# Adding the rooms to a whole slot of codes in one VectorE instruction instead of one per half

## The chip, the cores and the metric

One Trainium2 chip, one core of it. The engines are named as in the profile: PE (TensorE matmul), PEld (its weight loads), DVE (VectorE), ACT (ScalarE), POOL (GpSimd) and SP (SyncE, which only issues transfers here). The metric is the device time of one execution in microseconds (us); lower is better.

## What is computed

The reference is two graph layers over 4096 nodes with 64 features and a dense 4096 x 4096 adjacency matrix `adj`, most of whose entries are zero. What matters here:

```python
# layer 0
h = relu(layernorm(x))
support = (A > 0) @ h                     # A is adj without its diagonal
x = x + d * gru_cell(support, h) + d * gru_cell(gat(h, A), h)      # d is the diagonal of adj
# layer 1
h = relu(layernorm(x)); s = h @ weight
mask = adj != 0
rank = cumsum(mask, axis=1); deg = rank[:, -1:]
k = minimum(deg, 100); pos = rank - (deg - k)
w = mask * where(pos > 0, 0.5 ** (k - pos), 0)      # the last 100 neighbours, halving from the end
out = x + w @ s + bias
```

## The kernel before

**Tiling.** The matrix is handled as 32 slots of 128 source nodes by 4096 target nodes; a slot has two halves of 2048 columns. The first stage (to about 203 us) streams `adj` from HBM, takes signs on ACT, multiplies on PE for layer 0, and on DVE turns each entry of `signs` into a one-byte code and keeps a running count in `room_t`. `room_t` then holds, for every target node and partition, how many neighbours stand behind it: the room, one byte for each of 4096 columns.

**Codes and weights.** The exponent of a layer 1 weight is code plus room. `code(n)` (line 637) adds the rooms to half n: it takes 2048 bytes of `room_t` and 2048 bytes of `signs` as 1024 uint16 values each, adds them and writes back in place. There are 64 halves. Halves are numbered in the order in which they are used (`order`, `half_at`), 8 to a unit of 4 slots, 8 units. `weigh(n)` then turns a half of codes into bf16 weights: mostly on ACT (line 432), and for n = 3, 7, 11, ... and 61 on DVE (line 647). It waits for the semaphore `coded`, and writes into one of 7 buffers (`places`), so it runs up to 7 halves ahead of PE.

**The second stage** (from about 203 us). For each unit u of 512 nodes there is a chain:

1. PE `cells(u)` multiplies for the GRU gates; ACT `gates(u)` (lines 446, 447) takes sigmoids; DVE `candidates(u)` (lines 688, 691); ACT takes the tanh (line 451); DVE `states(u)` (lines 698, 700, 702; each reads two tiles of SBUF); PE `to_rows(u)` turns the result into rows.
2. DVE `new_rows(u)` (lines 713 to 725) adds to `xs` and takes mean and variance.
3. POOL `norm(u)` makes the layer 1 input: three small instructions for the unit (lines 326, 328, 330), then five 128x128 instructions (lines 338, 341, 343, 346, 348) for the first pair of slots, and the same five for the second pair. All of them read SBUF.
4. PE `decayed(u, i)` multiplies slot i of the unit by its weights: 12 matmuls for each half, 96 for a unit. It waits for `norm` (the first pair for slots 0 and 1, the second for 2 and 3) and for `weigh`.

Every engine runs its instructions in the order in which the code lists them, and waits at semaphores. On PE the order in unit u is `decayed(u, 0)`, `to_rows(u + 1)`, `cells(u + 2)`, then the other three slots. On DVE `code` has no partner to wait for once the rooms are ready, so where it stands is free: its 64 instructions are laid between the steps of the chain, two units ahead of their use. In the loop over u, DVE runs `new_rows(u + 1)`, `weigh`, `candidates(u + 2)`, three codes, `states(u + 2)`, one code, `weigh`, four codes.

All times in this document count from the start of the span.

Of the kernel before, what the change touches and what calls it, by code (L numbers as in the profile page):

```python
# [14 lines left out]
ALU = mybir.AluOpType  # L15
# [7 lines left out]
TW = N // 2  # L23
# [35 lines left out]
def fast_layers(nc, outer, block, run_flag, run, stored, adj, adj_diag, x, WT, a2, wie, wie_neg, whe, win, whn, bie, bhe, bin_, bhn, w1, b1, out):  # L59
    assert MAX_NEIGH + 1 < FLAG - 1  # L60
    with ExitStack() as ctx:
# [62 lines left out]
        room_pairs = room_t[:, :].bitcast(U16)  # L124
        codes = signs[:, :].bitcast(U8)
        pairs = signs[:, :].bitcast(U16)
# [38 lines left out]
        def unit_slots(u):  # L165

            at = u // 2 * 2 * BC + u % 2 * 2
            return at, at + 1, at + BC, at + BC + 1

        order = [s for u in range(UNITS) for s in unit_slots(u)]  # L170

        def half_at(m):

            return order[m // 2] * 2 + m % 2
# [6 lines left out]
        def on_vector(n):  # L181

            return n % 4 == 3 or n == 2 * S - 3

        def weighed_by(n):

            return sum(on_vector(k) == on_vector(n) for k in range(n + 1))
# [173 lines left out]
        def _(act):  # L361
# [57 lines left out]

            def weigh(n):  # L420

                act.wait_ge(coded, n + 1)
                if n >= DEPTH:
                    act.wait_ge(weights_used, n - DEPTH + 1)
                elif n >= 4:

                    act.wait_ge(weighed, weighed_by((0, 0, 0, 0, 1, 2, 5)[n]))
                    if n == 5:
                        act.wait_ge(weighed_v, 1)
                elif n == 2:  # L430
                    act.wait_ge(turned, Q)
                act.activation(places[n % DEPTH], codes[:, half_at(n) * TW:(half_at(n) + 1) * TW], ACT.Relu,  # L432
                               bias=flag_off[:, :], scale=float(UNIT)).then_inc(weighed, 1)
# [33 lines left out]
            weigh(0)  # L467
            gates(0)
            weigh(1)
            candidates(0)  # L470
            weigh(2)
# [26 lines left out]
        def _(dve):  # L498
            seen = {}

            def link(ins, s):

                seen[s.name] = seen.get(s.name, 0) + 1
                ins.then_inc(s, 1)
                dve.wait_ge(s, seen[s.name])
                return seen[s.name]
# [126 lines left out]
            def code(n):  # L633

                v = n % 2
                half = pairs[:, half_at(n) * (TW // 2):(half_at(n) + 1) * (TW // 2)]
                dve.tensor_tensor(half, room_pairs[:, v * (TW // 2):(v + 1) * (TW // 2)], half, ALU.add).then_inc(coded, 1)  # L637

            def weigh(n):


                dve.wait_ge(coded, n + 1)
                if n >= DEPTH:
                    dve.wait_ge(weights_used, n - DEPTH + 1)
                elif n == 3:
                    dve.wait_ge(turned, Q)
                dve.tensor_scalar(places[n % DEPTH].bitcast(U16), codes[:, half_at(n) * TW:(half_at(n) + 1) * TW], float(UNIT),  # L647
                                  -float(UNIT * FLAG), ALU.mult, ALU.add).then_inc(weighed_v, 1)
# [14 lines left out]
            n = link(dve.tensor_scalar(e0, mx, -1.0, NEG_INF, ALU.mult, ALU.add), att)  # L663
# [60 lines left out]
                        dve.wait_ge(gru_v, u * GV + 8 + n + 2 * pair)  # L724
                        dve.bn_aggr(mean_var[:, n, :], moments[:, n, :]).then_inc(gru_v, 1)  # L725

            code(2)
            mix(0)
            code(3)
            code(4)  # L730
            candidates(0)
            code(5)
            mix(1)
            states(0)
            mix(2)
            mix(3)
            code(6)
            code(7)
            weigh(3)
            new_rows(0)  # L740
            code(8)
            code(9)
            candidates(1)
            code(10)
            code(11)
            states(1)
            for n in range(12, 16):
                code(n)
            for u in range(UNITS):
                if u + 1 < UNITS:  # L750
                    new_rows(u + 1)
                    weigh(8 * u + 7)
                if u + 2 < UNITS:
                    candidates(u + 2)
                    for n in range(3):
                        code(8 * u + 16 + n)
                    states(u + 2)
                    code(8 * u + 19)
                if u + 1 < UNITS:
                    weigh(8 * u + 11)  # L760
                if u + 2 < UNITS:
                    for n in range(4, 8):
                        code(8 * u + 16 + n)

                if u == 1:
                    seen[flag_step.name] = 4
                    link(dve.tensor_reduce(excess[:, 0:1], npos, AX_X, ALU.add), flag_step)
                    link(dve.tensor_reduce(excess[:, 1:2], sign_sum[:, :], AX_X, ALU.add), flag_step)
                    link(dve.tensor_tensor(excess[:, 2:3], excess[:, 0:1], excess[:, 1:2], ALU.subtract), flag_step)
                    link(dve.tensor_scalar(has, deg, float(REACH), None, ALU.is_gt), flag_step)  # L770
                    link(dve.tensor_reduce(excess[:, 3:4], has, AX_X, ALU.add), flag_step)
                    link(dve.tensor_tensor(excess[:, 0:1], excess[:, 2:3], excess[:, 3:4], ALU.add), flag_step)
# [1327 lines left out]
```

## Time and profile before

| | before |
|---|---|
| median of 3 runs | 354.91 us (354.76 to 359.27) |
| the profiled execution, its own time | 354.41 us |
| its span in the trace | 352.6 us |
| PE busy | 334.6 us (95%) |
| DVE busy | 264.5 us (75%) |
| ACT busy | 256.7 us (73%) |
| POOL busy | 149.4 us (42%) |
| line 637, the additions of rooms | 64 instructions, 48.1 us |
| share of PE in the chain that ended last | 87% |

The span is what the trace covers; the execution's own time is 1.8 us longer. A row of a timeline gives the start, the duration, the engine, the line, the operation, output<-input, and the shapes; like instructions that follow each other are one row with their number (x2), whose duration runs from the first start to the last end. Two instructions of DVE in a row overlap by about 0.08 us, since the next one is started while the last one drains.

### The profile page before, as it was taken

What the parts mean: (1) busy time and instruction counts of PE and PEld (TensorE: products, weight loads), DVE (VectorE), ACT (ScalarE), POOL (GpSimd) and SP (SyncE); (2) the same over time, 40 slices, a digit from 0 to 9 for tenths busy, and PEclk for the clock granted to TensorE, in tenths of its full rate; (3) what the DMA queues carried; (4) which work ended last, traced back from release to release, by engine and by line L of the source; (5) the groups of instructions that cost most, each with busy time, mean ns of one, the idle gap of its engine ahead of it and who ended that gap; (6) DMA issues with size and microseconds to landing.
All of it is one profiled execution on the core that took longest, in us unless ns stands there. A gap on an engine that the chain in (4) does not pass through costs nothing.

```text
span 352.6 us, 7377 instructions
## 1 busy us (share of the span) xinstructions
PE 334.6 (95%) x2753; PEld 183.5 (52%) x2755; DVE 264.5 (75%) x629; ACT 256.7 (73%) x256; POOL 149.4 (42%) x259
## 2 busy tenths in 40 slices
PE   7999999999999999999999997649999999999995
PEld 5455555555555555555555575325555555555454
DVE  3567677777776776777776856997999999999514
ACT  4767767777677776867685859737988989889900
POOL 5221243234323322432341000095685966967770
PEclk9999999999999999999999999869999999999999
DMA  7999999999999999999997040020010000000003
GB/s 265 399 410 395 361 373 405 375 350 349 347 349 349 357 360 350 341 358 352 343 346 277 0 108 16 2 60 2 1 43 20 2 0 3 2 3 0 2 4 126
DMA packets 13977, 72.29 MB, mean 205 GB/s; under 512 B 2992, under 2 KB 4208, under 8 KB 5744
## 3 DMA queue, kind: packets, MB, share of 16 engines
q1 hardware_dynamic: 13696, 71.69, 56.3%
q8 instruction: 24, 0.39, 0.4%
q14 instruction: 17, 0.14, 0.1%
q10 hardware_dynamic: 240, 0.07, 0.1%
HBM read 68.60 MB, written 1.05 MB: 198 GB/s over the span
## 4 chain that ended last, share of the span: by engine, by line
PE 87%; DVE 3%; ACT 3%; issue 3%; POOL 2%; DMA 1%; SPq 0%; ACTq 0%; DVEq 0%
PE ps L792 87%; DMA tiles<-in_adj 1%; ACT counts L432 1%; DVE signs L637 1%; DVE r_t L700 0%; ACT nn_t L451 0%; DVE r_t L698 0%; ACT L462 0%; POOL rest_f L346 0%; DVE h L647 0%; POOL rs_t L326 0%; POOL rs_t L330 0%; POOL rs_t L328 0%; ACT tiles L438 0%; DVE r_t L702 0%
## 5 line engine op out<-in xcount | busy, mean ns | idle before, releaser
L382 ACT ACTIVATE signs<-tiles 128x2048 fp8e4<-128x2048 f32 x64 | 121.9, 1904 | 44.7 <-DVE tiles L575 37.3
L792 PE MATMUL ps<-tiles,h 128*64 128x512 f32 x512 | 122.1, 592 | 1.4 <-DVE tiles L575 1.4
L792 PEld LDWEIGHTS ps<-tiles,h 128*64 128x64 f32 x512 | 43.1, 137 | 42.9 <-issue 35.6
L792 PE MATMUL ps<-signs,low_b 128*64 128x512 fp8e4 (+1 forms) x364 | 60.8, 379 | 0.0
L792 PE MATMUL ps<-signs,rest_f 128*64 128x512 fp8e4 (+1 forms) x364 | 60.7, 379 | 0.0
L303 POOL TENSOR_TENSOR rest_f<-h 128x64 f32<-128x64 f32 x32 | 15.6, 487 | 100.3 <-PE ps L792 85.3
L524 DVE TENSOR_SCALAR signs<-signs 128x1024 uint16<-128x1024 uint16 x64 | 27.1, 424 | 35.9 <-PE ps L792 35.9
L637 DVE TENSOR_TENSOR signs<-room_t,signs 128x1024 uint16<-128x1024 uint16 x64 | 48.1, 797 | 0.7 <-ACT room_t L418 0.7
L539 DVE TENSOR_TENSOR signs<-room_t,signs 128x1024 uint16<-128x1024 uint16 x64 | 46.1, 720 | 0.0
L432 ACT ACTIVATE signs<-signs,flag_off 128x2048 int16<-128x2048 uint8 x20 | 39.5, 1992 | 5.4 <-PE ps L792 3.4
L792 PE MATMUL ps<-signs,h 128*64 128x512 fp8e4 x256 | 40.1, 379 | 0.1
L792 PEld LDWEIGHTS ps<-signs,h 128*64 128x64 bf16 x256 | 17.8, 110 | 34.2 <-issue 31.8
L432 ACT ACTIVATE counts<-signs,flag_off 128x2048 int16<-128x2048 uint8 x14 | 27.6, 1992 | 7.4 <-PE ps L792 7.4
L326 POOL TENSOR_TENSOR rs_t<-mean_var,consts_t 128x4 f32<-128x4 f32 x8 | 8.3, 1035 | 57.9 <-DVE mean_var L725 57.9
L792 PEld LDWEIGHTS ps<-signs,low_b 128*64 128x64 bf16 x364 | 24.3, 110 | 15.0
L792 PEld LDWEIGHTS ps<-signs,rest_f 128*64 128x64 bf16 x364 | 24.3, 110 | 14.7
L528 DVE TENSOR_SCALAR signs<-signs 128x1024 uint16<-128x1024 uint16 x64 | 29.1, 455 | 0.1
L432 ACT ACTIVATE h<-signs,flag_off 128x2048 int16<-128x2048 uint8 x13 | 25.7, 1991 | 2.1 <-PE ps L792 2.1
L543 DVE TENSOR_SCALAR room_t<-signs 128x1024 uint16<-128x1024 uint16 x64 | 27.1, 424 | 0.1
L792 PE MATMUL ps<-tiles,cell_w 64*64 64x256 f32 x384 | 24.3, 399 | 1.6 <-ACT tiles L438 1.6
L575 DVE TENSOR_TENSOR tiles<-tiles,offdiag 128x128 f32<-128x128 f32 x32 | 9.1, 284 | 17.6 <-DMA tiles<-in_adj 17.6
L792 PE MATMUL ps<-counts,h_f 128*64 128x512 bf16 x76 | 15.5, 401 | 5.7 <-issue 5.7
(135 smaller groups left out, 491.2 us busy)
## 6 DMA issues: line engine op xcount, KB each, us to landing
tiles<-in_adj SPq DMA_DIRECT2D x64, 1024.0 KB, 5.5
tiles<-tiles SPq DMA_DIRECT2D x16, 128.0 KB, 2.3
out<-xs SPq DMA_DIRECT2D x4, 256.0 KB, 2.9
xs<-in_x SPq DMA_DIRECT2D x5, 192.0 KB, 9.4
cell_w<-in_wie SPq DMA_DIRECT2D x2, 48.0 KB, 7.2
cell_w<-in_whe SPq DMA_DIRECT2D x2, 48.0 KB, 7.4
cell_w<-in_whn SPq DMA_DIRECT2D x2, 48.0 KB, 7.9
xs<-in_x SPq DMA_DIRECT2D x1, 64.0 KB, 2.0
```

Of the source, the lines that this page charges most:

```text
L303: pool.tensor_tensor(rest[:, k, :], hs, top, ALU.subtract).then_inc(staged, 1)
L326: pool.tensor_tensor(rs_t[:, :], var, eps_4, ALU.add).then_inc(gru_p, 1)
L382: act.activation(signs[:, it * (2 * N) + u * TW:it * (2 * N) + (u + 1) * TW].bitcast(FP8), tiles[:, u * TW:(u + 1) * TW], ACT.Sign, accum_ ...
L432: act.activation(places[n % DEPTH], codes[:, half_at(n) * TW:(half_at(n) + 1) * TW], ACT.Relu, bias=flag_off[:, :], scale=float(UNIT)).the ...
L524: dve.tensor_scalar(half_of(n), half_of(n), ONE_BITS * 257, None, ALU.bitwise_and).then_inc(stripped, 1)
L528: dve.tensor_scalar(half_of(n), half_of(n), TO_MARK, None, ALU.mult).then_inc(marked, 1)
L539: dve.tensor_tensor(half_of(n), room_of(half), half_of(n), ALU.add).then_inc(lane_coded, 1)
L543: dve.tensor_scalar(room_of(half), half_of(n), (FLAG - 1) * 257, None, ALU.bitwise_and)\
L575: dve.tensor_tensor(tiles[:, own], tiles[:, own], offdiag[:, :], ALU.mult).then_inc(own_step, 1)
L637: dve.tensor_tensor(half, room_pairs[:, v * (TW // 2):(v + 1) * (TW // 2)], half, ALU.add).then_inc(coded, 1)
L792: return pe.matmul(dst, lhsT, rhs, start=start, stop=stop, skip_group_check=True)
```

## The change

From slot 1 of the order on, the two halves of a slot are coded by one instruction, `code_slot(m)`: 2048 uint16 values of `signs` plus all 2048 uint16 values of `room_t`. Halves 0 and 1 stay with `code`. The semaphore `coded` rises once for a slot, so `weigh(n)` on ACT and DVE waits for `coded_by(n)`: n + 1 for halves 0 and 1, else n // 2 + 2.

```diff
+        def coded_by(n):
+            return n + 1 if n < 2 else n // 2 + 2
...
-                act.wait_ge(coded, n + 1)
+                act.wait_ge(coded, coded_by(n))
...
+            def code_slot(m):
+                both_halves = pairs[:, order[m] * TW:(order[m] + 1) * TW]
+                dve.tensor_tensor(both_halves, room_pairs, both_halves, ALU.add).then_inc(coded, 1)
...
-                dve.wait_ge(coded, n + 1)
+                dve.wait_ge(coded, coded_by(n))
...
-            code(2)
             mix(0)
-            code(3)
-            code(4)
+            code_slot(1)
             candidates(0)
-            code(5)
+            code_slot(2)
             mix(1)
...
             new_rows(0)
-            code(8)
-            code(9)
+            code_slot(4)
             candidates(1)
-            code(10)
-            code(11)
+            code_slot(5)
             states(1)
-            for n in range(12, 16):
-                code(n)
+            code_slot(6)
+            code_slot(7)
...
                     candidates(u + 2)
-                    for n in range(3):
-                        code(8 * u + 16 + n)
+                    code_slot(4 * u + 8)
                     states(u + 2)
-                    code(8 * u + 19)
+                    code_slot(4 * u + 9)
...
-                    for n in range(4, 8):
-                        code(8 * u + 16 + n)
+                    code_slot(4 * u + 10)
+                    code_slot(4 * u + 11)
```

In the changed kernel `code` is line 641, 646 is `code_slot`, 656 is `weigh`, 697 and 700 are `candidates`, 707, 709 and 711 are `states`.

DVE before, between `new_rows(0)` (its last row is the first one here) and the end of the codes of unit 1. `room_t` holds the rooms, `signs` the codes, `nn_t` the candidates, `r_t` the new states:

```order
L725 BN_AGGR mean_var<-moments 128x2 x2
L637 TENSOR_TENSOR signs<-room_t,signs 128x1024 x2
L688 SCALAR_TENSOR_TENSOR nn_t<-ps,cell_b,r_t 128x512
L691 TENSOR_TENSOR nn_t<-nn_t,ps 128x512
L637 TENSOR_TENSOR signs<-room_t,signs 128x1024 x2
L698 TENSOR_TENSOR r_t<-tiles,nn_t 128x512
L700 TENSOR_TENSOR r_t<-r_t,z_t 128x512
L702 TENSOR_TENSOR r_t<-r_t,nn_t 128x512
L637 TENSOR_TENSOR signs<-room_t,signs 128x1024 x4
```

The same place after the change:

```order
L734 BN_AGGR mean_var<-moments 128x2 x2
L646 TENSOR_TENSOR signs<-room_t,signs 128x2048
L697 SCALAR_TENSOR_TENSOR nn_t<-ps,cell_b,r_t 128x512
L700 TENSOR_TENSOR nn_t<-nn_t,ps 128x512
L646 TENSOR_TENSOR signs<-room_t,signs 128x2048
L707 TENSOR_TENSOR r_t<-tiles,nn_t 128x512
L709 TENSOR_TENSOR r_t<-r_t,z_t 128x512
L711 TENSOR_TENSOR r_t<-r_t,nn_t 128x512
L646 TENSOR_TENSOR signs<-room_t,signs 128x2048 x2
```

Nothing has changed places here; each pair of 128x1024 rows has become one of 128x2048.

DVE in a unit of the loop, before, from the candidates of unit u + 2 to the start of the next new rows:

```order
L691 TENSOR_TENSOR nn_t<-nn_t,ps 128x512
L637 TENSOR_TENSOR signs<-room_t,signs 128x1024 x3
L698 TENSOR_TENSOR r_t<-tiles,nn_t 128x512
L700 TENSOR_TENSOR r_t<-r_t,z_t 128x512
L702 TENSOR_TENSOR r_t<-r_t,nn_t 128x512
L637 TENSOR_TENSOR signs<-room_t,signs 128x1024
L647 TENSOR_SCALAR signs<-signs 128x2048
L637 TENSOR_TENSOR signs<-room_t,signs 128x1024 x4
```

And after:

```order
L700 TENSOR_TENSOR nn_t<-nn_t,ps 128x512
L646 TENSOR_TENSOR signs<-room_t,signs 128x2048
L707 TENSOR_TENSOR r_t<-tiles,nn_t 128x512
L709 TENSOR_TENSOR r_t<-r_t,z_t 128x512
L711 TENSOR_TENSOR r_t<-r_t,nn_t 128x512
L646 TENSOR_TENSOR signs<-room_t,signs 128x2048
L656 TENSOR_SCALAR signs<-signs 128x2048
L646 TENSOR_TENSOR signs<-room_t,signs 128x2048 x2
```

Here the work of one half has moved: two halves instead of three are coded before the states, and six instead of five behind them.

## Rows read from the trace of the kernel before

**Rows 1.** The page: span, busy time of each engine, the group of line 637.

```profile
span 352.6 us, 7377 instructions
PE 334.6 (95%) x2753; PEld 183.5 (52%) x2755; DVE 264.5 (75%) x629; ACT 256.7 (73%) x256; POOL 149.4 (42%) x259
L637 DVE TENSOR_TENSOR signs<-room_t,signs 128x1024 uint16<-128x1024 uint16 x64 | 48.1, 797 | 0.7 <-ACT room_t L418 0.7
```

**Rows 2.** Busy us by stretches: length, PE, PEld, DVE, ACT, POOL, clock, DMA.

```profile
228.50:234.22 5.72, 0.00 (x0) 0.03 (x1) 5.57 (x9) 3.76 (x5) 5.23 (x9) 0.68 0.00 0
234.22:315.16 80.94, 80.94 (x854) 45.84 (x856) 77.23 (x149) 69.40 (x48) 59.04 (x72) 0.98 0.06 14
```

**Rows 3.** Timeline of DVE, first new rows to states of unit 1.

```profile
226.86 0.42 DVE L715 TENSOR_TENSOR xs<-xs,nn_t 128x256 f32<-128x256 f32 x1
...
228.26 1.26 DVE L637 TENSOR_TENSOR signs<-room_t,signs 128x1024 uint16<-128x1024 uint16 x2
229.44 0.74 DVE L688 SCALAR_TENSOR_TENSOR nn_t<-ps,cell_b,r_t 128x512 f32<-128x512 f32 x1
230.21 0.69 DVE L691 TENSOR_TENSOR nn_t<-nn_t,ps 128x512 f32<-128x512 f32 x1
230.82 0.74 DVE L637 TENSOR_TENSOR signs<-room_t,signs 128x1024 uint16<-128x1024 uint16 x1
231.48 0.77 DVE L637 TENSOR_TENSOR signs<-room_t,signs 128x1024 uint16<-128x1024 uint16 x1
232.29 0.76 DVE L698 TENSOR_TENSOR r_t<-tiles,nn_t 128x512 f32<-128x512 f32 x1
233.09 0.77 DVE L700 TENSOR_TENSOR r_t<-r_t,z_t 128x512 f32<-128x512 f32 x1
233.90 0.77 DVE L702 TENSOR_TENSOR r_t<-r_t,nn_t 128x512 f32<-128x512 f32 x1
```

**Rows 4.** Timeline of POOL: the norm of unit 0, first pair of slots.

```profile
228.42 0.55 POOL L326 TENSOR_TENSOR rs_t<-mean_var,consts_t 128x4 f32<-128x4 f32 x1 [37.87 <-DVE mean_var L725]
229.05 1.33 POOL L328 TENSOR_TENSOR rs_t<-rs_t,consts_t 128x4 f32<-128x4 f32 x1
...
230.61 0.40 POOL L338 TENSOR_TENSOR h_f<-xs,mean_var 128x128 f32<-128x128 f32 x1
231.10 0.85 POOL L341 TENSOR_SCALAR h_f<-h_f 128x128 f32<-128x128 f32 x1
232.03 0.48 POOL L343 TENSOR_TENSOR h_f<-h_f,rs_t 128x128 f32<-128x128 f32 x1
232.59 0.73 POOL L346 TENSOR_TENSOR rest_f<-h_f 128x128 f32<-128x128 f32 x1
233.39 0.73 POOL L348 TENSOR_TENSOR low_b<-rest_f 128x128 bf16<-128x128 f32 x1
```

**Rows 5.** Timeline of DVE: two codes alone, and the states of unit 0.

```profile
212.79 1.29 DVE L637 TENSOR_TENSOR signs<-room_t,signs 128x1024 uint16<-128x1024 uint16 x2 [0.68 <-ACT room_t L418]
...
220.82 0.69 DVE L698 TENSOR_TENSOR r_t<-tiles,nn_t 128x512 f32<-128x512 f32 x1 [0.32 <-ACT nn_t L451]
```

**Rows 6.** Timelines of DVE, ACT, POOL and PE, during the norm of unit 3.

```profile
273.72 2.19 DVE L637 TENSOR_TENSOR signs<-room_t,signs 128x1024 uint16<-128x1024 uint16 x3
274.35 0.71 ACT L451 ACTIVATE nn_t<-nn_t,cell_b 128x512 f32<-128x512 f32 x1
277.05 0.73 POOL L348 TENSOR_TENSOR low_b<-rest_f 128x128 bf16<-128x128 f32 x1
278.65 0.38 PE L792 MATMUL ps<-h,h_f 128*64 128x512 bf16 x2
```

**Rows 7.** Timelines of DVE and PE before and behind the last new rows.

```profile
322.16 3.10 DVE L637 TENSOR_TENSOR signs<-room_t,signs 128x1024 uint16<-128x1024 uint16 x4
324.14 1.10 PE L792 MATMUL ps<-both,r_t 128*128 128x64 f32 x8
333.97 0.19 PE L792 MATMUL ps<-ones_f,excess 128*1 128x1 f32 x2 [0.83 <-POOL low_b L348]
```

More of the change, by code:

```diff
@@ L736, in _ @@
             mix(3)
-            code(6)
-            code(7)
+            code_slot(3)
             weigh(3)
             new_rows(0)
-            code(8)
-            code(9)
+            code_slot(4)
             candidates(1)
-            code(10)
-            code(11)
+            code_slot(5)
             states(1)
-            for n in range(12, 16):
-                code(n)
+            code_slot(6)
+            code_slot(7)
             for u in range(UNITS):
```

## The prediction

> **What bounds the kernel now.** I read the page first: PE is busy 95% of the span, and the additions of rooms (line 637) are 64 instructions of DVE worth 48.1 us [rows 1]. Less work on DVE helps only where PE waits for DVE. So I looked at the chain that ended last for the places in the second stage where PE does not follow PE, and took them apart with the table of busy times by stretches. There are two. PE stands still for 5.7 us and starts `decayed(0, 0)` at 234.22; from there it is busy for 80.94 of 80.94 us [rows 2]. The other is 0.83 us before 333.97, at the first weights of the last unit, put down to POOL line 348 [rows 7]. In between PE sets the pace, and DVE, ACT and POOL only have to be in time.
>
> Both waits end with the same thing: the last of the five POOL instructions for the first pair of slots of a `norm`. So the timelines of DVE and POOL have to be laid side by side. POOL's line 338 takes 0.40 us at 230.61, where it started just before a code. Line 341 starts at 231.10, while a code runs from 230.82 to 231.56, and ends at 231.95: 0.39 after the code. Line 343 ends at 232.51, 0.26 after the next code (232.25). Line 346 ends at 233.32, 0.26 after line 698 (233.06). Line 348 ends at 234.12, 0.26 after line 700 (233.86) [rows 3, 4]. Each POOL instruction waits for the DVE instruction that was running and has two SBUF inputs, gets in between it and the next, and holds that one up a little in turn (0.74 to 0.77 instead of 0.69) [rows 3]. **One POOL instruction passes per DVE instruction, whatever the length of the latter.** `norm(0)` needs five such gaps; PE starts 0.10 us behind the last.
>
> **The change part by part.**
>
> *Length of the new instruction.* No row has it. An f32 addition of 256 elements takes 0.42 us and one of 512 takes 0.69 [rows 3], so 1.04 ns per element and 0.16 fixed. A code of 1024 uint16 lasts as long as 512 f32: of its 1.29 us for two, the second adds 0.60 [rows 5], so one alone is 0.69. At that rate, 2048 uint16 take 0.16 + 1.07 = 1.22 us. The bounds: 1.29 (two as they are) and 2.29 (if the fast rate of uint16 is lost); below, 1.07 (nothing fixed at all). I take 1.22, since shape, type and operands are those of line 637. With the overlap of 0.08 to the next instruction, a pair costs 1.14 instead of 1.21 alone.
>
> *What DVE saves.* 31 pairs x 0.07 = 2.2 us, and more where POOL gets in between: four codes take 3.10 us [rows 7], a pitch of 0.74 to 0.80, so 1.5 to 1.6 a pair, against 1.22 + 0.20 - 0.08 = 1.34. About 5 us in all. None of it is on the path by itself: behind 234.22 PE does not wait for DVE.
>
> The Trainium skill says in "VectorE: DVE Perf Modes", section on the TRN2 errata, that a VectorE instruction with SBUF sources pays a fixed term of about 150 cycles, and that one large tile pays it once. An estimate by that page is 31 x 0.16 = 4.8 us less on DVE, and 4.8 us off the time if DVE were the bound. The rows give less than half of it, since consecutive instructions overlap, and PE is the bound.
>
> *The opening, to 226.4.* `mix(0)` no longer stands behind half 2, but PE's next step waits for ACT, so nothing is gained. Between `candidates(0)` and `states(0)` there were one code and `mix(1)`, and DVE then idled 0.32 us for ACT's tanh [rows 5]. Now it is a slot: 1.14 instead of 0.60, 0.54 more; the idle time and the usual overlap (0.08) take 0.40 of it, and `states(0)` starts about 0.14 later.  Codes 6 and 7 become one and give 0.07 back. `new_rows(0)` starts 0.05 to 0.07 later. Sum so far: +0.05.
>
> *The wait before 234.22.* I redo the two timelines with the new length, 0.05 shifted [rows 3, 4].
> - `code_slot(4)` runs 228.31 to 229.50 (it replaces two codes that ended at 229.52). Line 326 waits for its end: 229.56 instead of 228.97. Line 328 starts at 229.64; it no longer meets a code, so it takes 1.04, as it does in the other units (1.33 here, while it waited for the second code), to 230.68. Lines 330 and 338 follow; 338 starts at 230.90, 0.29 later than before.
> - `code_slot(5)` starts at 230.80, before line 338. So 338, which had slipped through ahead of a code, now waits until 232.04 and ends 232.30.
> - `states(1)` starts at 232.33 when the tanh is there. The gap behind line 698 (233.02) goes to line 341, that behind 700 (233.83) to 343, that behind 702 (234.63) to 346, which ends 234.89. `code_slot(6)` runs from 234.55 to 235.97, and line 348 ends 0.26 behind it, at 236.23.
> - PE starts at 236.33 instead of 234.22: **+2.1 us**. POOL is one gap behind, and the gap that it falls into is 1.42 us wide.
>
> What is late next: all of PE's remaining work, by the same 2.1 us, since it ran without a pause.
>
> *Units 1 and 2.* DVE's idle time before `states` (it waits for the tanh in both) grows, as a slot is shorter than three codes; POOL passes lines 341 and 343 in it. Redone in the same way, line 348 ends where it did. Cost 0.
>
> *Unit 3.* Six small instructions of DVE stand ahead of `new_rows(3)` and make it late, before and after. Now: slot 273.72 to 274.94, line 338 to 275.20; `states` from 275.10 (tanh ends 275.06), line 341 behind 698 at 276.18, 343 behind 700 at 276.86, 346 behind 702 at 277.67. Line 348, which ended at 277.78, meets a slot that runs to 278.75 and ends at 279.01. PE wants it at 278.65 [rows 6]: **+0.4 us**.
>
> *The end.* Behind the last `states` DVE had five codes and a `weigh`, and was free at 325.26, when PE's `to_rows(7)` ended too (324.14 + 1.10 = 325.24) [rows 7]. Now it has three slots and the `weigh`: 1.34 + 1.23 + 1.13 + 1.45 = 5.15 us from 320.12, free at 325.27. The half that moved behind the states costs what the merging gives. `norm(7)` has no codes beside it. The 0.83 us wait stays: 0, with +0.3 if the slot takes 1.29 under contention, and no gain possible, since `to_rows(7)` ends there too.
>
> *ACT and waits.* `weigh` waits now for a whole slot. In the loop halves are coded a whole unit before they are weighed, and in the opening one slot ahead of ACT, whose instruction is longer than a slot. Cost 0; if that cover were gone, at most the 1.22 us of a slot, once.
>
> **Sum:** 0.05 is in the 2.1; 2.1 + 0.4 = +2.5 us. The profiled execution had 354.41 us, which gives 356.9; the median of the runs is 0.5 above it, 357.4. I put 357.2.
>
> **The rivals.**
>
> *A, hidden anyway: 354.9 (up to 0.4 either side).* POOL doesn't need a gap between instructions but gets in during a long one, or the arbitration differs for 2048 elements. For it: no row has an addition of this length beside POOL. Against it: lines 341 to 348 end at the same 0.26 or 0.39 us behind whatever DVE instruction ran, four times in a row. Not slower. It decides when a POOL instruction that meets a slot takes under 0.6 us.
>
> *B, line 338 wins the race: 355.7 to 356.1.* It starts only 0.10 us after `code_slot(5)`. If it gets in first, the four others use the gaps behind the slot, 698, 700 and 702 and the last ends at 234.9: +0.8, with or without the 0.4 of unit 3.
>
> The Trainium skill has a rule against this change, in "SBUF — State Buffer", section "Who interferes with whom": a VectorE instruction with two SBUF inputs and a GpSimd one that reads SBUF share a port, and whoever issues first keeps it for the whole instruction. The trace agrees so far as codes of 0.7 us go; by the page line 338 loses the race by 0.10 us and the forecast holds, not A or B.
>
> *C, the fast rate is lost: 375.* A slot is then 2.29 us, 2.4 in steps beside POOL, instead of some 1.55 for a pair: 0.86 more, 26 times from 234.22 on, is 22 us. DVE had 3.7 us to spare in that stretch (77.23 busy of 80.94) [rows 2], so some 18 us stay, and the 2.5. DVE takes over as the bound from 1.55 + 3.7 / 26 = 1.7 us a slot. Against it: the operands are contiguous uint16 as before.
>
> **How the numbers follow.** Forecast 0.50 (356.3 to 358.0), A 0.24 (of which a few tenths of a gain 0.06), B 0.16, C 0.03, and 0.07 for further late gaps in units 4 to 6, at 1.3 us each: 358 to 361. The range from 354.6 to 358.8 leaves out C, the upper half of the last case and a little of A: about 0.12. A measurement of this kernel can tell about 2% (7 us) from no change; only C is beyond it. Faster 0.01, within 0.95, slower 0.04.
>
> **What would show it.** In the timeline of the changed kernel: line 646 at 1.22 us alone and 1.42 beside POOL (C: over 2); PE's start of `decayed(0, 0)` at 236.3 (A: 234.3; B: 235.0), with line 348 of POOL ending 0.1 us before; POOL's line 338 in `norm(0)` at 1.4 us instead of 0.40; a PE wait of some 0.4 us at unit 3; the wait before the last unit still 0.8. DVE's busy time falls by 2 to 5 us while the time rises. If PE starts at 234.3 and the time is 355, the gap-per-instruction reading is wrong.

## The result and the profile after

| | before | changed |
|---|---|---|
| median, 22 runs each | 355.46 us | 358.59 us |
| lowest | 354.34 us | 357.36 us |
| ratio, with 95% interval | | 1.0082 (1.0061 to 1.0103) |
| the profiled execution, its own time | 354.41 us | 357.44 us |
| its span | 352.6 us | 355.4 us |
| DVE busy | 264.5 us | 259.0 us |
| POOL busy | 149.4 us | 157.2 us |

The changed kernel is slower by 0.8%, some 2.9 us: within the 2% that the prediction calls no change, but its interval does not hold one. 358.6 lies inside the predicted range, 1.4 us above the predicted 357.2. DVE has 5.5 us less to do, and POOL is busy for 7.8 us more with the same instructions. The page of the changed kernel, span, busy times and the new group:

```profile
span 355.4 us, 7348 instructions
PE 337.8 (95%) x2755; PEld 183.4 (52%) x2755; DVE 259.0 (73%) x598; ACT 256.8 (72%) x256; POOL 157.2 (44%) x259
L646 DVE TENSOR_TENSOR signs<-room_t,signs 128x2048 uint16<-128x2048 uint16 x31 | 39.9, 1305 | 0.0
```

31 instructions of 1.3 us each now do what 62 did before (all 64: 48.1 us [rows 1]). Line 646 by itself, shortest, median and longest in ns:

```profile
L646 DVE TENSOR_TENSOR signs<-room_t,signs x31: 1192/1224/1418, 214.5 to 326.2; 128x2048 uint16<-128x2048 uint16 x31
```

It takes 1.22 us alone and 1.42 where a POOL instruction holds it up.

**The wait before the first weights.** POOL in `norm(0)`, first pair. This is a second trace of the same changed kernel (why there are two is told with the experiments); the lines stand 4 higher than before, 342 answers to 338 and 352 to 348:

```profile
228.44 1.09 POOL L330 TENSOR_TENSOR rs_t<-mean_var,consts_t 128x4 f32<-128x4 f32 x1 [37.93 <-DVE mean_var L734]
229.61 1.01 POOL L332 TENSOR_TENSOR rs_t<-rs_t,consts_t 128x4 f32<-128x4 f32 x1
...
230.85 1.40 POOL L342 TENSOR_TENSOR h_f<-xs,mean_var 128x128 f32<-128x128 f32 x1
232.34 1.06 POOL L345 TENSOR_SCALAR h_f<-h_f 128x128 f32<-128x128 f32 x1
233.48 0.51 POOL L347 TENSOR_TENSOR h_f<-h_f,rs_t 128x128 f32<-128x128 f32 x1
234.06 0.73 POOL L350 TENSOR_TENSOR rest_f<-h_f 128x128 f32<-128x128 f32 x1
234.87 1.26 POOL L352 TENSOR_TENSOR low_b<-rest_f 128x128 bf16<-128x128 f32 x1
```

and DVE and PE beside it:

```profile
228.28 1.19 DVE L646 TENSOR_TENSOR signs<-room_t,signs 128x2048 uint16<-128x2048 uint16 x1
...
230.77 1.22 DVE L646 TENSOR_TENSOR signs<-room_t,signs 128x2048 uint16<-128x2048 uint16 x1
232.31 0.69 DVE L707 TENSOR_TENSOR r_t<-tiles,nn_t 128x512 f32<-128x512 f32 x1 [0.32 <-ACT nn_t L455]
...
236.23 0.64 PE L795 MATMUL ps<-counts,h_f 128*64 128x512 bf16 x2 [7.66 <-issue]
```

Read them against [rows 3, 4]. Line 342 starts 0.08 us after a slot that runs to 231.99, and ends at 232.25, 0.26 behind it: 1.40 us instead of 0.40. Line 352 meets the next slot and takes 1.26 instead of 0.73. PE's pause grows from 5.73 to 7.66 us and `decayed(0, 0)` starts at 236.23.

**The other two places.** In the first trace, POOL's last instruction for unit 3 and PE behind it, then the last unit:

```profile
279.67 1.26 POOL L352 TENSOR_TENSOR low_b<-rest_f 128x128 bf16<-128x128 f32 x1
280.98 0.41 PE L795 MATMUL ps<-h,h_f 128*64 128x512 bf16 x2 [0.16 <-POOL low_b L352]
```

```profile
334.32 1.48 POOL L347 TENSOR_TENSOR h_f<-h_f,rs_t 128x128 f32<-128x128 f32 x1
336.80 0.19 PE L795 MATMUL ps<-ones_f,excess 128*1 128x1 f32 x2 [1.31 <-POOL low_b L352]
```

These answer to [rows 6] and [rows 7]: line 352 takes 1.26 instead of 0.73 and PE, whose matmuls follow each other every 0.22 us, now waits; before the last unit it waits 1.31 instead of 0.83.

### The profile page after: what moved, and what is told of

Same layout as the page of the kernel before. It is cut to its first block, busy times and chain, and to the rows that moved or that the text cites. A ratio compares the mean times of both kernels' runs of the same rounds, so it can differ in the third digit from the quotient of the medians.

```text
span 355.4 us, 7348 instructions
## 1 busy us (share of the span) xinstructions
PE 337.8 (95%) x2755; PEld 183.4 (52%) x2755; DVE 259.0 (73%) x598; ACT 256.8 (72%) x256; POOL 157.2 (44%) x259
## 3 DMA queue, kind: packets, MB, share of 16 engines
HBM read 68.60 MB, written 1.05 MB: 196 GB/s over the span
## 4 chain that ended last, share of the span: by engine, by line
PE 78%; DVE 7%; POOL 4%; ACT 3%; issue 3%; DMA 3%; SPq 1%; ACTq 0%; DVEq 0%
PE ps L795 78%; DMA tiles<-in_adj 3%; DVE signs L646 3%; ACT counts L436 1%; POOL rs_t L332 1%; DVE r_t L709 1%; POOL rs_t L330 1%; DVE r_t L707 1%; ACT signs L386 1%; POOL h_f L347 1%; POOL h_f L342 0%; POOL low_b L352 0%; POOL h_f L345 0%; ACT nn_t L455 0%; ACT L466 0%
## 5 line engine op out<-in xcount | busy, mean ns | idle before, releaser
L543 DVE TENSOR_TENSOR signs<-room_t,signs 128x1024 uint16<-128x1024 uint16 x64 | 46.0, 719 | 0.0
L646 DVE TENSOR_TENSOR signs<-room_t,signs 128x2048 uint16<-128x2048 uint16 x31 | 39.9, 1305 | 0.0
L795 PE MATMUL ps<-tiles,cell_w 64*64 64x256 f32 x384 | 25.4, 412 | 1.6 <-ACT tiles L442 1.6
L795 PE MATMUL ps<-signs,h_f 128*64 128x512 bf16 x108 | 20.7, 380 | 0.0
```

Source lines behind the costliest of these rows:

```text
L543: dve.tensor_tensor(half_of(n), room_of(half), half_of(n), ALU.add).then_inc(lane_coded, 1)
L646: dve.tensor_tensor(both_halves, room_pairs, both_halves, ALU.add).then_inc(coded, 1)
L795: return pe.matmul(dst, lhsT, rhs, start=start, stop=stop, skip_group_check=True)
```

## The experiments

**How they are read.** The second stage begins up to 4.5 us earlier or later in one trace than in another, with the same code ahead of it, so times within the second stage are counted from its first `cell_w` matmul. The parts: to `decayed(0, 0)`; from there to `to_rows(1)`; units 1 and 2 (to `to_rows(3)`); unit 3; units 4 to 6; from `to_rows(7)` to the first matmul of the last unit. All are differences between starts of PE in the trace (us), beside the ratio to the kernel before in timed runs.

| kernel | to decayed(0, 0) | to to_rows(1) | units 1, 2 | unit 3 | units 4-6 | last | sum | ratio (interval) |
|---|---|---|---|---|---|---|---|---|
| before | 22.63 | 4.26 | 28.54 | 14.31 | 42.80 | 9.83 | 122.4 | |
| changed, trace 1 | 23.32 | 5.26 | 28.53 | 14.88 | 42.80 | 10.31 | 125.1 | 1.0082 (1.0061 to 1.0103) |
| changed, trace 2 | 24.68 | 4.95 | 28.53 | 14.89 | 42.80 | 10.31 | 126.2 | |
| e1 halves, new order | 22.83 | 4.34 | 28.54 | 15.10 | 42.80 | 10.31 | 123.9 | 1.0022 (0.9987 to 1.0057) |
| e2 slots in the opening | 24.68 | 5.14 | 28.53 | 14.32 | 42.80 | 10.31 | 125.8 | 1.0062 (1.0027 to 1.0096) |
| e3 slots in the loop | 22.63 | 4.06 | 28.53 | 14.88 | 42.81 | 10.31 | 123.2 | 1.0056 (1.0024 to 1.0089) |
| e4 slots behind states | 20.97 | 5.26 | 28.67 | 15.09 | 42.80 | 10.31 | 123.1 | 1.0013 (0.9990 to 1.0037) |
| e5 one input | 20.95 | 5.26 | 28.67 | 14.86 | 42.80 | 10.31 | 122.9 | 0.9971 (0.9938 to 1.0003) |
| e6 before, busy PE | 22.58 | 4.16 | 28.53 | 14.31 | 42.80 | 9.84 | 122.2 | 0.9983 (0.9954 to 1.0013) |
| e7 quiet norm | 20.00 | 4.04 | 28.54 | 14.27 | 42.80 | 10.31 | 120.0 | 0.9927 (0.9899 to 0.9954) |
| e8 quiet norm, busy PE | 19.96 | 2.71 | 29.99 | 14.27 | 42.80 | 10.31 | 120.0 | 0.9928 (0.9902 to 0.9954) |
| e9 quiet at both ends | 20.00 | 4.14 | 28.54 | 14.27 | 42.80 | 9.24 | 119.0 | 0.9914 (0.9884 to 0.9943) |
| e10 before, end only | 22.64 | 4.02 | 28.53 | 14.33 | 42.80 | 8.98 | 121.3 | 0.9976 (0.9949 to 1.0003) |
| e11 quiet norm, halves | 20.35 | 4.39 | 28.54 | 14.27 | 42.80 | 10.31 | 120.7 | 0.9954 (0.9926 to 0.9981) |

Each ratio is taken against the kernel before, timed beside the version; e1 to e11 have 12 executions each (e9 has 9). For e12, the changed kernel once more, there is one execution.

The theory: POOL's instructions pass one by one between DVE's, so longer DVE instructions make `norm` longer, at three places where PE waits for it (theory L). Rivals: the order of the codes costs, not their length (O); the loss comes from where TensorE's clock falls (K); all of it comes from the loop (M).

### e1: length undone, order kept

```diff
             def code_slot(m):
-                both_halves = ...
-                dve.tensor_tensor(both_halves, room_pairs, both_halves, ALU.add).then_inc(coded, 1)
+                for v in range(2):
+                    code(2 * m + v)
```

> The changed kernel with each whole-slot addition put back as two additions of a half, in the place where the slot stands now: length undone, order kept. Theory L (POOL passes once per VectorE instruction, so the length of an instruction is what costs): decayed(0, 0) starts at 234.2 to 234.4 as before, no wait of PE at unit 3 above 0.3 us; but six halves instead of five behind the states now delay the last new rows by about 0.8 us, so the wait before the last unit is 1.5 instead of 0.8. In all +0.5 to +1.2 us against the kernel before. Theory O (the order costs, not the length): +2.8 us like the change. Theory K (the extra 1.0 us after the first weights comes with where TensorE's clock falls, by chance): the time at the lower clock changes without any tie to the codes.

Measured: `decayed(0, 0)` comes at 22.83, 0.20 later than before, where the same order with slots has 24.68. So 1.85 of the 2.05 us of this place are the length. The order has a price of its own: six halves behind the states make `new_rows` late, PE waits 0.60 us for DVE within unit 3 (the expectation allowed 0.3), and the last wait is 1.3. The trace has 1.5 us more than before (0.5 to 1.2 expected), the timed runs 0.8 with a ratio interval that holds one. O is out for the late start of the first weights. At unit 3 and in the last unit the new order with halves loses no less than with slots (15.10 and 10.31), so e1 shows nothing for the length there.

### e2 and e3: one half of the change each

```diff
 e2, in the loop:
-                    code_slot(4 * u + 8)
+                    for n in range(3):
+                        code(8 * u + 16 + n)
                     states(u + 2)
-                    code_slot(4 * u + 9)
+                    code(8 * u + 19)
...
-                    code_slot(4 * u + 10)
-                    code_slot(4 * u + 11)
+                    for n in range(4, 8):
+                        code(8 * u + 16 + n)
```

e3 is the reverse: the opening of the kernel before, the loop of the change. `coded_by` follows in both.

> Whole-slot additions only in the opening (slots 1 to 7), the loop as before with halves in the order 3, 1, 4. Theory L: the part of the loss that arises before unit 1 stays: decayed(0, 0) starts 0.8 to 2.1 us late, and with the lower clock of the first weights +1.8 us when unit 1 begins; nothing is added at units 3 and 7, where PE's slack is larger because it is late. In all +1.0 to +2.1 us. Theory M (all of the loss comes from the loop, the opening is only shifted noise): 0 +- 0.3 us.

> Whole-slot additions only in the loop over the units, the opening as before. Theory L: decayed(0, 0) starts at 234.2; PE waits about 0.5 us for POOL at unit 3 and 1.3 instead of 0.8 before the last unit: +0.9 to +1.1 us in all. Theory M: +2.8 us. If the two halves of the change add up, e2 and e3 together give the +2.8 of the change.

Measured: e2 loses 2.05 us before `decayed(0, 0)`, 0.88 behind it at the lower clock, nothing at unit 3, and, against the expectation, 0.48 in the last unit: 3.4 in its trace, where at most 2.1 was expected. e3 loses nothing in the opening, 0.57 at unit 3 and 0.48 in the last unit, as expected; the 0.2 us less between are the clock. In timed runs they lose 2.2 and 2.0 us. Since e2 loses with no slot in the loop, M falls. The opening is the larger part in the traces; the timed runs don't rank the two. The two do not add up, since both have the last loss in full. For e3 the timed runs lie above what the parts of its trace show (0.8). Its span also ends 6.0 us after the last matmul instead of 4.2 to 4.4 as in the other traces, which no part holds, so one trace isn't enough to say where the rest is.

### e4: the slots behind the states

```diff
             new_rows(0)
-            code_slot(4)
             candidates(1)
-            code_slot(5)
             states(1)
+            code_slot(4)
+            code_slot(5)
             code_slot(6)
```

> The changed kernel, but in the opening slots 4 and 5 stand behind states(1), so that between new_rows(0) and the last POOL instruction of the first pair no addition of rooms is left beside POOL. Theory L: POOL's seven instructions take about their undisturbed times (0.2, 1.04, 0.2, 0.4, 0.53, 0.4, 0.4 plus 0.08 between), so decayed(0, 0) starts at 232.5 to 233.0 instead of 235.0, and units 3 and 7 cost what they cost in the change: total between -1.5 and +0.3 us against the kernel before. Rival: POOL is slow in this stretch for its own reasons; then decayed(0, 0) starts at 234.2 or later and the total is +2 or more.

Measured: 20.97, 3.7 us earlier than the changed kernel's second trace and 1.7 earlier than before. Against the kernel before, 0.9 of it is lost again in units 1 to 3 (28.67 and 15.09; 0.6 of that is the loss at unit 3 that the changed kernel has too, and PE now also waits 0.25 us for `new_rows(3)`), 1.0 at the lower clock and 0.5 in the last unit. The ratio is 1.0013: the start came where theory L puts it, the total is +0.5 us where at most +0.3 was expected. The gain was used up behind it.

### e5: as long, but with one input

Slots 4 and 5 are replaced, so halves 8 to 11 get no rooms:

```diff
+            def one_input(m):
+                dve.tensor_reduce(excess[:, 3:4], pairs[:, order[m] * TW:order[m] * TW + 1024], AX_X, ALU.max).then_inc(coded, 1)
...
-            code_slot(4)
+            one_input(4)
             candidates(1)
-            code_slot(5)
+            one_input(5)
```

> The changed kernel in which the additions of slots 4 and 5 are replaced by an instruction of DVE that lasts about as long (a maximum over 1024 elements) but reads one SBUF input; halves 8 to 11 get no rooms, which changes the weights. DVE stays as busy beside POOL. Theory L with the reason that the two engines share a way to SBUF: POOL's five instructions before decayed(0, 0) no longer wait for these two, so the first three take 0.40, 0.53 and 0.40 us and PE starts 22.6 us or less after its first cell_w matmul counted to decayed(0, 0) as 20.9 to 21.5 (changed kernel with the same opening in e2: 24.7; e4: 21.0). Rival (POOL is slow whenever DVE is busy, or waits for DVE's semaphores): 23.3 to 24.7 as in the change.

DVE of e5, then POOL in the same stretch:

```profile
228.49 1.19 DVE L650 TENSOR_REDUCE excess<-signs 128x1 f32<-128x1024 uint16 x1
229.60 0.74 DVE L701 SCALAR_TENSOR_TENSOR nn_t<-ps,cell_b,r_t 128x512 f32<-128x512 f32 x1
230.37 0.69 DVE L704 TENSOR_TENSOR nn_t<-nn_t,ps 128x512 f32<-128x512 f32 x1
230.98 1.21 DVE L650 TENSOR_REDUCE excess<-signs 128x1 f32<-128x1024 uint16 x1
```

```profile
228.66 0.20 POOL L330 TENSOR_TENSOR rs_t<-mean_var,consts_t 128x4 f32<-128x4 f32 x1 [37.92 <-DVE mean_var L738]
...
230.17 0.40 POOL L342 TENSOR_TENSOR h_f<-xs,mean_var 128x128 f32<-128x128 f32 x1
230.66 0.53 POOL L345 TENSOR_SCALAR h_f<-h_f 128x128 f32<-128x128 f32 x1
231.28 0.40 POOL L347 TENSOR_TENSOR h_f<-h_f,rs_t 128x128 f32<-128x128 f32 x1
231.75 0.40 POOL L350 TENSOR_TENSOR rest_f<-h_f 128x128 f32<-128x128 f32 x1
```

DVE is as busy as with the slots, for 1.19 and 1.21 us. POOL passes under it as if it were not there: line 330 takes 0.20 instead of 1.09, and lines 347 and 350 both start and end within the second of the two. `decayed(0, 0)` comes at 20.95. So neither a busy DVE nor a semaphore holds POOL up here (these two raise `coded` like the slots), but what the instruction does with SBUF.

e5 changes more than the number of inputs: the maximum reads 1024 values and writes one, where a slot reads twice 2048 and writes 2048. The rows in between settle the writing. Lines 701 and 704 are `candidates(1)`; each reads one tile of SBUF and one from PSUM (`ps`) and writes 128x512 values to SBUF, and beside them lines 342 and 345 take 0.40 and 0.53 us, as when DVE is idle. What is left is the second input from SBUF. It is not the only thing that holds POOL up: `weigh`, with one input, does too, as the last unit will show.

By the Trainium skill ("SBUF — State Buffer", section "Who interferes with whom"), a VectorE instruction with two SBUF inputs contends with a GpSimd instruction that reads SBUF, one with a single input outside the fast two-port modes does not, and `tensor_reduce` never does. The traces agree with all three: in the second trace of the change line 342 started 0.08 us after a slot and waited 1.0 us, and in e5 lines 342 and 345 are not held up by lines 701 and 704, nor lines 347 and 350 by the maximum.

### e6: matmuls in PE's pauses

```diff
             spread_weights(3)
+            for _ in range(24):
+                mm(ps[:, 3, 0:P], later[:, :], later[:, :], True, True)
             to_rows(0)
             cells(1)
             pe.wait_ge(mixed, Q)
+            for _ in range(36):
+                mm(ps[:, 0, 0:P], later[:, :], later[:, :], True, True)
```

> The kernel before, with small matmuls put into PE's two pauses of the opening (24 before to_rows(0), 36 before decayed(0, 0)), whose result nothing reads. Theory K (a pause lowers TensorE's clock, and the 4.1 to 5.3 us from decayed(0, 0) to to_rows(1) are matmuls at the lower level): the granted clock stays at 1.0 from to_rows(0) on, cells(1) takes 4.3 us instead of 5.5 and decayed(0, 0) with its successor 2.7 to 3.2 instead of 4.3: the total falls by 1 to 2 us. If the clock is lowered for another reason, the added matmuls change nothing, or cost what they take beyond the pause (up to 1 us).

Busy time by stretches of its trace (length, PE, PEld, DVE, ACT, POOL, granted clock, DMA): `to_rows(0)` to the end of `cells(1)`, the added matmuls, what is left of the pause, the first weights:

```profile
222.90:229.00 6.10, 3.71 (x55) 2.61 (x56) 5.96 (x13) 4.05 (x3) 0.00 (x0) 1.00 0.01 3
229.00:231.50 2.50, 2.49 (x44) 2.01 (x36) 2.50 (x10) 2.50 (x4) 1.60 (x2) 1.00 0.00 0
231.50:235.60 4.10, 0.02 (x2) 0.02 (x2) 3.96 (x7) 2.17 (x2) 3.69 (x8) 0.94 0.00 0
235.60:240.00 4.40, 4.40 (x26) 1.94 (x27) 3.58 (x5) 0.09 (x1) 3.52 (x5) 0.67 0.55 123
```

The clock was at its upper level all through `cells(1)`, but my 36 matmuls filled only 2.2 us of the pause; after 4.1 us of idling the granted clock was 0.67 over the first weights, so they ran at the lower level for about two thirds of the time. `cells(1)` took 3.9 us instead of 4.2, with 0.9 us in it in which it waited for `new_rows(0)` on DVE (the 5.5 us of the expectation are `to_rows(0)` and `cells(1)` together). So nothing came of it: `decayed(0, 0)` at 22.58, the part behind it 4.16 against 4.26, ratio 0.9983 with one inside the interval, against 1 to 2 us expected. `norm(0)`, not the clock, sets the start, and a filling that ends early doesn't help what follows.

### e7 and e11: an order that goes by the theory

```diff
             mix(0)
             code_slot(1)
-            candidates(0)
+            weigh(3)
             code_slot(2)
+            candidates(0)
             mix(1)
-            states(0)
             mix(2)
+            states(0)
             mix(3)
             code_slot(3)
-            weigh(3)
             new_rows(0)
             code_slot(4)
             candidates(1)
-            code_slot(5)
             states(1)
+            code_slot(5)
```

and the six small instructions of unit 1 stand ahead of `states` instead of ahead of the next new rows. e11 is e7 with every slot as two halves.

> A version that goes by theory L, on top of the changed kernel: in the opening weigh(3) and slot 2 stand before candidates(0), mix(2) before states(0), slot 3 before new_rows(0), only slot 4 between new_rows(0) and candidates(1), slots 5 to 7 behind states(1); the six small instructions of unit 1 stand in DVE's idle time before states. Theory L: decayed(0, 0) starts 2 to 3 us earlier than in the kernel before, no wait at unit 3, the wait before the last unit 1.3 as in the change: total -1.5 to -2.5 us against the kernel before. Rival (PE's speed in the opening is set by its clock and by ACT, not by the norm): -0.5 to +0.5.

> e7 with each whole-slot addition as two additions of a half in the same place: is the merging worth anything once the order is right? Theory L: the norm of unit 0 sees the same DVE instructions but for slot 4, so decayed(0, 0) starts as in e7 within 0.2 us; DVE is busy 3 to 5 us longer and new rows come up to 0.9 us later, inside PE's slack: total within 0.8 us of e7, more likely above it. Rival (merging itself is the gain): 2 us or more above e7.

POOL of e7, from `norm(0)`:

```profile
230.38 0.40 POOL L342 TENSOR_TENSOR h_f<-xs,mean_var 128x128 f32<-128x128 f32 x1
230.87 0.53 POOL L345 TENSOR_SCALAR h_f<-h_f 128x128 f32<-128x128 f32 x1
231.49 0.40 POOL L347 TENSOR_TENSOR h_f<-h_f,rs_t 128x128 f32<-128x128 f32 x1
231.97 0.40 POOL L350 TENSOR_TENSOR rest_f<-h_f 128x128 f32<-128x128 f32 x1
232.44 0.40 POOL L352 TENSOR_TENSOR low_b<-rest_f 128x128 bf16<-128x128 f32 x1
```

All five are at their undisturbed length. e7 is 2.6 us faster than the kernel before (ratio 0.9927) and has no wait at unit 3 (14.27). e11, with the same order and no merging, is 1.6 us faster than the kernel before (0.9954). So most of what e7 gains is order. Merging on top of it is worth 1.0 us by the ratios, a little more than the 0.8 expected, and 0.7 by the traces; the two intervals overlap, so whether it is worth anything isn't settled.

### e8: e7 with matmuls in PE's pauses

> e7 with small matmuls in PE's two pauses (20 and 20). If both causes are separate, the gains add: -2.5 to -4.5 us against the kernel before. If the shorter pause of e7 already keeps the clock up, it equals e7.

Measured: here the clock does stay up, and the first weights take 2.71 instead of 4.04 us. But the ratio equals that of e7. The 1.3 us went into units 1 and 2 (29.99 instead of 28.54), where PE came too early. PE's waits in the second stage of e8, in us, times, longest:

```profile
PE ps L795 <- POOL low_b L352: 3.1, 2, 1.8
PE ps L795 <- DVE nn_t L722: 0.9, 1, 0.9
```

Of the first row 1.8 us are what is left of the pause and 1.3 the wait before the last unit. The second row is a wait for `new_rows(1)`, which the slots behind the states hold back; 0.3 us more passed before the first weights of unit 1. The expectation that the gains add was wrong.

### e9 and e10: the last norm

```diff
         def on_vector(n):
-            return n % 4 == 3 or n == 2 * S - 3
+            return n % 4 == 3
```

ACT makes the weights of half 61, in its turn. e9 has this on top of e7, e10 on the kernel before.

> e7 with the weights of half 61 made by ACT instead of DVE, so that one of the three long DVE instructions beside the last norm is gone. Theory L: POOL's line 347, which in the change and in e7 waits 1.1 us for it, takes 0.40; the wait of PE before the last unit falls from 1.3 to 0.1 to 0.5 us: total 0.8 to 1.2 us below e7, ratio to the kernel before about 0.990. Rival (the last norm is bound by something else, or ACT is now late): no change against e7, or slower.

> The kernel before with that one edit of e9 alone. Theory L: POOL's line 346 in the last norm takes 0.40 instead of 1.26, PE no longer waits 0.83 us before the last unit, to_rows(7) to the last unit 9.0 to 9.1 instead of 9.83: total -0.8 us. Rival: 0.

The last norm in e10, and PE behind it:

```profile
334.91 0.40 POOL L346 TENSOR_TENSOR rest_f<-h_f 128x128 f32<-128x128 f32 x1
335.38 0.40 POOL L348 TENSOR_TENSOR low_b<-rest_f 128x128 bf16<-128x128 f32 x1
...
335.84 0.19 PE L790 MATMUL ps<-ones_f,excess 128*1 128x1 f32 x2
```

Line 346 takes 0.40 instead of 1.26, the wait is gone, and the last part falls from 9.83 to 8.98 us, in e9 from 10.31 to 9.24. The traces are clear; the timed ratio of e10 (0.9976) has one just inside its interval. e9 still waits 0.24 us there. Against e7 its trace has 1.0 us less, as expected, its ratio 0.5 us less with an interval that overlaps. It has the lowest ratio of all, 0.9914, about 3.1 us below the kernel before (medians 352.24 and 355.98).

### e12: the change once more

> The changed kernel once more, unedited, for a second trace. In its first trace cells(1) ran at the lower clock and took 1.0 us longer, so that candidates(1) came 0.8 us late and three of POOL's instructions passed in the idle time; decayed(0, 0) started 23.3 us after the first cell_w matmul. If that was where the clock happened to fall in that execution, this trace shows cells(1) at 4.2 to 4.5 us and decayed(0, 0) at 24.7 as in e2, whose opening is the same. If the long cells(1) belongs to the kernel, it shows 23.3 again.

In the first trace of the changed kernel `decayed(0, 0)` came at 23.32, 1.4 us earlier than my forecast. PE there at `cells(1)`, the stretch around it (the seventh number is the granted clock), and DVE behind it:

```profile
225.13 5.23 PE L795 MATMUL ps<-tiles,cell_w 64*64 64x256 f32 x48
```

```profile
223.20:230.40 7.20, 7.13 (x56) 4.55 (x56) 6.33 (x15) 4.97 (x5) 1.75 (x2) 0.53 0.01 2
```

```profile
230.44 0.75 DVE L697 SCALAR_TENSOR_TENSOR nn_t<-ps,cell_b,r_t 128x512 f32<-128x512 f32 x1 [0.83 <-PE ps L795]
231.22 0.69 DVE L700 TENSOR_TENSOR nn_t<-nn_t,ps 128x512 f32<-128x512 f32 x1
231.83 1.22 DVE L646 TENSOR_TENSOR signs<-room_t,signs 128x2048 uint16<-128x2048 uint16 x1
```

POOL there:

```profile
230.97 0.40 POOL L342 TENSOR_TENSOR h_f<-xs,mean_var 128x128 f32<-128x128 f32 x1
231.46 0.53 POOL L345 TENSOR_SCALAR h_f<-h_f 128x128 f32<-128x128 f32 x1
```

and in the second trace:

```profile
224.44 4.13 PE L795 MATMUL ps<-tiles,cell_w 64*64 64x256 f32 x48
```

In the first, `cells(1)` took 1.1 us longer at the lower clock (0.53 of full granted over that stretch). `candidates(1)` waited for it, so `code_slot(5)` began at 231.83 instead of 230.77. Lines 342 and 345 passed ahead of it, not in DVE's idle time, as the expectation has it, but beside lines 697 and 700, which read one tile of SBUF each: rival B's outcome, reached in another way. The second trace has 24.68, as e2 has. So both cases occur in the same kernel, by where the clock happens to fall. That this makes part of its spread from 357.36 to 360.58 us is likely, but two traces don't show it.

## Why the prediction was right, and where its steps were off

**The mechanism** (one POOL instruction per DVE instruction with two SBUF inputs) is shown for the wait before the first weights: e1 takes away the length alone, and e5 puts DVE instructions as long in the same two places that don't hold POOL up. For unit 3 and the last unit it is read from the rows; e7, e9 and e10 take those waits away by moving or removing DVE instructions.

**Length of the new instruction:** 1.22 and 1.42 us forecast, 1.224 and 1.418 measured. C is out, and so is A: POOL's 128x128 instructions that meet a slot take 1.26 and 1.40 us, not under 0.6. **DVE's saving:** about 5 us forecast, 5.5 measured; as forecast it bought nothing. (The product 31 x 0.16 in the prediction is 5.0, not 4.8; nothing rests on it.)

**The wait before 234.22:** +2.1 forecast, +2.05 in e2 and the second trace, start at 236.33 against 236.23. Row by row the working held: line 338 (now 342) at 1.4 us, line 348 (352) behind `code_slot(6)`. In the first trace it was +0.69, rival B's size.

**Behind it the prediction had no term, and one was missing.** "What is late next: all of PE's remaining work, by the same 2.1 us" took the clock for granted. The part from `decayed(0, 0)` to `to_rows(1)`, 4.26 before, was 5.26 and 4.95: 0.7 to 1.0 us more at the lower clock. Over all traces but e8's it is 4.0 to 5.3 with no tie to the codes that I can show (e4 and e5 have 5.26 with an early start, e2 5.14 with a late one), so this term is partly chance. That it is longer after a longer pause is not shown.

**Unit 3:** +0.4 forecast, +0.57 and +0.58 measured, and gone in e7, where line 352 no longer meets a slot and takes 0.73.

**The end:** "The 0.83 us wait stays" was wrong; it became 1.31. The step that failed is "`norm(7)` has no codes beside it". It has none, but three long `weigh` instructions, timed by PE, and POOL must fit between them. POOL and DVE of the kernel before, there:

```profile
331.70 0.40 POOL L343 TENSOR_TENSOR h_f<-h_f,rs_t 128x128 f32<-128x128 f32 x1
...
331.95 1.23 DVE L647 TENSOR_SCALAR signs<-signs 128x2048 uint16<-128x2048 uint8 x1 [1.36 <-PE ps L792]
```

and DVE of the changed kernel, beside whose line 347 (334.32, above) it stands:

```profile
334.31 1.23 DVE L656 TENSOR_SCALAR signs<-signs 128x2048 uint16<-128x2048 uint8 x1 [1.36 <-PE ps L795]
```

Before, line 343 slipped in 0.25 us ahead of the last `weigh` and took 0.40. In the change it began 0.01 us behind it and took 1.48. That it came 0.26 us late was decided one race earlier. Counted from the start of `to_rows(7)`, line 332 started at 4.47 us where line 328 had started at 4.34, since line 724 of `new_rows(7)` took 0.56 us instead of 0.42 beside POOL's last instruction for the unit in front. The second `weigh` starts at 5.22 in both. Before, then in the change:

```profile
328.48 1.04 POOL L328 TENSOR_TENSOR rs_t<-rs_t,consts_t 128x4 f32<-128x4 f32 x1
329.36 1.23 DVE L647 TENSOR_SCALAR h<-signs 128x2048 uint16<-128x2048 uint8 x1 [1.02 <-PE ps L792]
```

```profile
330.97 2.02 POOL L332 TENSOR_TENSOR rs_t<-rs_t,consts_t 128x4 f32<-128x4 f32 x1
331.72 1.23 DVE L656 TENSOR_SCALAR h<-signs 128x2048 uint16<-128x2048 uint8 x1 [0.88 <-PE ps L795]
```

Line 328 got through; line 332, 0.13 us later, ended 0.04 us behind the `weigh` and took twice as long. So the rule of the Trainium skill that the prediction names ("SBUF — State Buffer", section "Who interferes with whom"), that whoever issues first keeps the port for the whole instruction, does not fit this row as the profile dates the starts: line 332 started 0.75 us ahead of the `weigh` and still waited for it.

The last part is 10.31 us in all kernels but the two with the old timing (before, e6) and the two in which the last of the three `weigh` is gone (e9, e10). I had looked at what stands beside the norm, but not at how close it was to the next collision.

**The sum:** 2.1 + 0.4 became, in the second trace, 2.05 + 0.69 + 0.58 + 0.48 = 3.8 us, in the first 0.69 + 1.00 + 0.57 + 0.48 = 2.7; the timed runs say 2.9. The two missing terms made up for the executions in which the first was small. The direction and the range held for the reason given; the closeness of the centre is in part luck.

## What to carry to other kernels

- An instruction of DVE with two SBUF inputs is not only DVE time. Where POOL has a chain of short instructions that someone waits for, merging DVE's into longer ones makes that chain longer, even while DVE's busy time falls. Look for it in POOL's durations: the same kind of instruction at 0.40 us undisturbed and at 0.73 and 1.40, there ending 0.26 us behind a DVE instruction.
- Merging instructions of an engine that isn't the bound can cost more than it gives. First move its free work out of the stretch in which the waited-for chain runs; here that gave 1.6 us without merging (e11) and 2.6 with it (e7), while merging without it lost 2.9.
- When a start shifts by 0.1 us, ask which race it was winning. A collision can cost the whole length of the other's instruction, not the shift.

## What the runs showed of the hardware that I had not expected

- A POOL instruction that starts 0.01 us behind a long DVE one waits for all of it: line 347 at 334.32 against line 656 at 334.31, 1.48 us instead of 0.40.
- A `weigh` on DVE (lines 647 and 656, one input, 2048 values in 1.23 us) keeps POOL out as a two-input addition does: 1.05 to 1.48 us for instructions of 0.20 to 0.40. A maximum over one input that takes as long for 1024 values doesn't (e5: 0.20 and 0.40).
- A POOL instruction that started first can still wait: line 332 started 0.75 us ahead of a `weigh` and ended 0.04 us behind it, 2.02 us instead of 1.04. In the last norm it takes 1.46 to 2.06 us in all traces but those of before, e6 and e10, where it starts earlier and takes 1.04.
- Small matmuls in PE's pauses kept the granted clock up where they reached nearly to the next work (e8: 1.8 us left idle, `decayed(0, 0)` in 2.71 us), and not where 4.1 us were left (e6: 4.16 us).
- Of two traces of one kernel, one was granted 0.53 of the full clock over `cells(1)` (5.23 us) and the other 0.67 (4.13 us), and this changed which of POOL's instructions met a slot on another engine: 1.4 us between the starts of `decayed(0, 0)`.
